# Layer 2 of a two-layer transformer: gate, low-rank and value projections as one matmul group

## The edit

- `wv` joins `ga` as one operand of 168 columns (8 gate, 32 low-rank, 128 value). The group stands in slot 4, where `ga` with 40 columns stood; the group of `wv` in slot 10 goes. Three token tiles land in X, the fourth in G0.
- VectorE reads each part in two instructions, one for each bank: the add of the gate's bias, the product that keeps the chosen expert's ranks (two copies, so four instructions), and the copy of the values. The copy moves from slot 11 to slot 6, ahead of stages 1 to 3 of the choice of the expert.
- The choice's scratch moves from X to G0. So chunk 0 of the hidden layer, which lands in G0, is begun in slot 8 and not 5, chunk 1 in slot 5 and not 6; the transposes of the low-rank part move from slot 8 to 9, the low-rank parts of chunks 0 and 1 from 9 to 10.

```diff
-        BEGUN_AT, HIDDEN_AT = {5: 0, 6: 1, 11: 2, 13: 3}, {9: (0, 1), 14: (2, 3)}
+        BEGUN_AT, HIDDEN_AT = {5: 1, 8: 0, 11: 2, 13: 3}, {10: (0, 1), 14: (2, 3)}
...
+        GV = GA + D
+        def gate_values(lo, width):
+            return [(slice(0, NT - 1), X[:, 0:(NT - 1) * GV].rearrange("p (t c) -> p t c", c=GV)[:, :, lo:lo + width]),
+                    (slice(NT - 1, NT), G[0][:, 0:GV].rearrange("p (t c) -> p t c", c=GV)[:, :, lo:lo + width])]
...
+                    pe.wait_ge(raw_ok, 2 * a.i + 1)
                     for i in range(NT):
-                        mm = pe.matmul(X[:, i * 40:(i + 1) * 40], xnT[:, i * P:(i + 1) * P], prm("ga"),
-                                       start=True, stop=True)
+                        bank, lo = (X, i * GV) if i < NT - 1 else (G[0], 0)
+                        mm = pe.matmul(bank[:, lo:lo + GV], xnT[:, i * P:(i + 1) * P], prm("ga_wv"), start=True, stop=True)
                     mm.then_inc(ga_ps, 1)
-                if k == 8 and on[1]:
+                if k == 9 and on[1]:
                     pe.wait_ge(top_chain.sem, top_chain.steps * (a.i + 1))
+                    pe.wait_ge(v_ok, a.i + 1)
...
-                if k == 10 and on[1]:
-                    pe.wait_ge(lowT_ok, a.i + 1)
-                    for i in range(NT):
-                        mm = pe.matmul(X[:, i * P:(i + 1) * P], xnT[:, i * P:(i + 1) * P], prm("wv"),
-                                       start=True, stop=True)
-                    mm.then_inc(v_ps, 1)
                 if k in BEGUN_AT and on[1]:
                     c = BEGUN_AT[k]
-                    if c < 2:
-                        pe.wait_ge(raw_ok, 2 * a.i + c + 1)
+                    if c == 0:
+                        pe.wait_ge(top_chain.sem, top_chain.steps * (a.i + 1))
+                        pe.wait_ge(v_ok, a.i + 1)
+                    elif c == 1:
+                        pe.wait_ge(raw_ok, 2 * a.i + 2)
...
-                te = lambda k: X[:, 256 + 128 * k:256 + 128 * k + NT * E1].rearrange("p (t e) -> p t e", e=E1)
+                te = lambda k: G[0][:, 256 + 128 * k:256 + 128 * k + NT * E1].rearrange("p (t e) -> p t e", e=E1)
...
-                    ch.step(tt(te(0), ga[:, :, 0:E1], prm("gate_b").rearrange("p (t e) -> p t e", e=E1), ALU.add))
+                    for tiles, logits in gate_values(0, E1):
+                        last = tt(te(0)[:, tiles, :], logits, prm("gate_b").rearrange("p (t e) -> p t e", e=E1)[:, tiles, :],
+                                  ALU.add)
+                    ch.step(last)
...
                     for lo in (0, 2 * LR):
-                        last = tt(low[:, :, lo:lo + LR].rearrange("p t (e r) -> p t e r", r=RANK),
-                                  ga[:, :, E1:40].rearrange("p t (e r) -> p t e r", r=RANK),
-                                  chosen.unsqueeze(3).to_broadcast([P, NT, E1, RANK]), ALU.mult)
+                        for tiles, ranks in gate_values(E1, LR):
+                            n = tiles.stop - tiles.start
+                            last = tt(low[:, tiles, lo:lo + LR].rearrange("p t (e r) -> p t e r", r=RANK),
+                                      ranks.rearrange("p t (e r) -> p t e r", r=RANK),
+                                      chosen[:, tiles, :].unsqueeze(3).to_broadcast([P, n, E1, RANK]), ALU.mult)
...
                     if k == 6 and on[1]:
+                        if past(4 * (a.i - 2)):
+                            dve.wait_ge(av_ps, 4 * (a.i - 2))
+                        for tiles, values in gate_values(GA, D):
+                            last = nc.vector.tensor_copy(V[:, a.par, tiles, :, 0:DH],
+                                                         values.rearrange("p t (h d) -> p t h d", d=DH))
+                        last.then_inc(v_ok, 1)
                         for stage in range(1, 4):
                             top1(a, stage)
-                    if k == 11 and on[1]:
-                        dve.wait_ge(v_ps, a.i + 1)
-                        if past(4 * (a.i - 2)):
-                            dve.wait_ge(av_ps, 4 * (a.i - 2))
-                        nc.vector.tensor_copy(V[:, a.par, :, :, 0:DH],
-                                              X[:, :].rearrange("p (t h d) -> p t h d", t=NT, d=DH)).then_inc(v_ok, 1)
```

More of the change, by code:

```diff
@@ L48 @@
 ]
+GA = E1 + E1 * RANK
 PARAMS1 = [
-    ("wq", D), ("wk", D), ("wv", D), ("wo", D),
-    ("ga", E1 + E1 * RANK), ("gate_b", NT * E1), ("wi", HID), ("wi_b", NC), ("wof", HID),
+    ("wq", D), ("wk", D), ("wo", D), ("ga_wv", GA + D), ("gate_b", NT * E1), ("wi", HID), ("wi_b", NC), ("wof", HID),
     ("wo_b", S),
@@ L719, in layer1 @@
         set_ok, dset_ok, rstd_ok, xn_ok = sem("set_ok"), sem("dset_ok"), sem("rstd_ok"), sem("xn_ok")
-        xT_ps, xT_ok, q_ps, k_ps, rope_ok, v_ps, v_ok = (sem("xT_ps"), sem("xT_ok"), sem("q_ps"), sem("k_ps"),
-                                                         sem("rope_ok"), sem("v_ps"), sem("v_ok"))
+        xT_ps, xT_ok, q_ps, k_ps, rope_ok, v_ok = (sem("xT_ps"), sem("xT_ok"), sem("q_ps"), sem("k_ps"),
+                                                         sem("rope_ok"), sem("v_ok"))
         raw_ok, swap_in = sem("raw_ok"), [sem("q_swap_in"), sem("k_swap_in")]
@@ L1186, in general @@
                     if i == c == 0:
-                        pe.wait_ge(v_ok, seq.i + 1)
+                        pe.wait_ge(lowT_ok, seq.i + 1)
                     mm = pe.matmul(X[:, i * P:(i + 1) * P], hid[:, c, i * P:(i + 1) * P],
@@ L1247, in top1 @@
                 ch, tt = top_chain, nc.vector.tensor_tensor
-                te = lambda k: X[:, 256 + 128 * k:256 + 128 * k + NT * E1].rearrange("p (t e) -> p t e", e=E1)
+                te = lambda k: G[0][:, 256 + 128 * k:256 + 128 * k + NT * E1].rearrange("p (t e) -> p t e", e=E1)
                 chosen = picked[:, :].rearrange("p (t e) -> p t e", e=E1)
                 per_t = best[:, :].unsqueeze(2).to_broadcast([P, NT, E1])
-                ga = X[:, 0:NT * 40].rearrange("p (t c) -> p t c", c=40)
                 if stage == 0:
@@ L1401, in layout1 @@
         "wq": v["L1_attn_Wq"].T, "wk": v["L1_attn_Wk"].T,
-        "wv": v["L1_attn_Wv"].T, "wo": v["L1_attn_Wo"].T,
-        "ga": np.concatenate([v["L1_ffn_gate_W"], A]).T, "gate_b": tiled(v["L1_ffn_gate_b"], NT),
+        "wo": v["L1_attn_Wo"].T,
+        "ga_wv": np.concatenate([v["L1_ffn_gate_W"], A, v["L1_attn_Wv"]]).T, "gate_b": tiled(v["L1_ffn_gate_b"], NT),
         "wi": v["L1_ffn_wi_W"].T, "wi_b": v["L1_ffn_wi_b"].reshape(NC, P).T, "wof": chunks(v["L1_ffn_wo_W"].T),
```

## What the kernel has to compute

```python
xn = layernorm(x)
q, k, v = rotary(xn @ Wq.T), rotary(xn @ Wk.T), xn @ Wv.T           # 16 heads of 8
attn = softmax(causal(q @ k.T * 8**-0.5)) @ v @ Wo.T
logits = xn @ gate_W.T + gate_b                                    # 8 experts
e = argmax(logits)                                                 # the first of the largest
ffn = relu(xn @ wi.T + wi_b + (xn @ A[e].T) @ B[e].T) @ wo.T + wo_b # 512 hidden, rank 4
x = x + attn + ffn
```

## Where the time went without the edit

| | |
|---|---|
| time, median of 3 runs | 1242.28 us (1240.97 to 1244.28) |
| profiled execution, its own time | 1251.47 us |
| its span | 1249.4 us |
| TensorE matmul busy | 1095.5 us, 88% |
| VectorE busy | 768.8 us, 62% |
| ScalarE busy | 592.4 us, 47% |
| GpSimd busy | 501.7 us, 40% |
| chain that ended last | TensorE 43%, DMA 8%, VectorE 7% |
| TensorE busy, 800 to 850 us | 49.12 of 50 us, granted clock 1.00 |

### Profiler output for the unedited kernel

How to read it: one execution, slowest core, us unless ns; L and a number is a source line. 1 busy time by engine, 2 the same in 40 slices (tenths; PEclk the granted TensorE clock), 3 DMA queues, 4 the chain that set the end, 5 groups by cost and what they waited for, 6 DMA issues and landing times.

```text
span 1249.4 us, 25227 instructions
## 1 busy us (share of the span) xinstructions
PE 1095.5 (88%) x10142; PEld 662.9 (53%) x10158; DVE 768.8 (62%) x1605; ACT 592.4 (47%) x818; POOL 501.7 (40%) x476
## 2 busy tenths in 40 slices
PE   2999999999996557999998999999989989987774
PEld 1576766767765324545555555554545555544332
DVE  2767778678674146766766667676666666655400
ACT  0534344344440111665665566666555656554461
POOL 0435344353343645264364265346336236230000
PEclk9999999999999767999999999999999999998876
DMA  5000000000000233333542543453353453351111
GB/s 191 18 9 18 9 18 9 10 18 10 1 1 6 58 75 86 79 100 89 126 109 84 122 110 96 119 129 105 89 113 91 110 123 96 96 114 36 45 63 53
DMA packets 83179, 88.49 MB, mean 71 GB/s; under 512 B 11495, under 2 KB 65784, under 8 KB 82936
## 3 DMA queue, kind: packets, MB, share of 16 engines
q1 hardware_dynamic: 63912, 56.86, 20.2%
q10 hardware_dynamic: 19152, 30.04, 7.5%
HBM read 43.28 MB, written 34.41 MB: 62 GB/s over the span
## 4 chain that ended last, share of the span: by engine, by line
PE 43%; DMA 8%; DVE 7%; issue 3%; ACT 3%; POOL 3%; SPq 0%; ACTq 0%; POOLq 0%
PE l_AVB L1110 11%; PE l_MB L1050 8%; DMA l_heads<-head_rows 6%; PE l_G L1165 5%; PE l_TB L1093 4%; PE l_X L1188 3%; PE l_MB L1068 3%; DVE l_negmax L1234 3%; PE l_TB L1068 2%; DVE l_negmax L1236 2%; ACT l_E L980 2%; PE l_G L1136 1%; PE l_G L1138 1%; PE l_X L1156 1%; PE l_X L1145 1%
## 5 line engine op out<-in xcount | busy, mean ns | idle before, releaser
L980 ACT ACTIVATE l_E<-l_TB 128x1024 f32<-128x1024 f32 x310 | 317.6, 1024 | 290.7 <-PE l_TB L1068 290.7
L1234 DVE TENSOR_REDUCE l_negmax<-l_MB 128x2 f32<-128x1024 f32 x124 | 151.1, 1218 | 115.1 <-PE l_MB L1068 115.1
L1050 PE MATMUL l_MB<-l_K,l_Q 48*128 48x512 bf16 x992 | 124.3, 309 | 69.0 <-DVE l_negmax L1234 36.0
L1236 DVE TENSOR_REDUCE l_negmax<-l_MB 128x2 f32<-128x768 f32 x124 | 118.7, 958 | 91.1 <-PE l_MB L1068 91.1
L1110 PE MATMUL l_AVB<-l_E,l_V 128*16 128x512 f32 (+3 forms) x2048 | 162.7, 462 | 2.9 <-ACT l_E L980 2.9
L908 POOL TENSOR_SCALAR l_mparts<-l_negmax 128x64 bf16<-128x64 f32 x16 | 6.2, 388 | 349.0 <-DVE l_negmax L1239 349.0
L1050 PEld LDWEIGHTS l_MB<-l_K,l_Q 48*128 48x128 bf16 x992 | 33.9, 94 | 199.0 <-DVE l_negmax L1234 66.0
L1093 PE MATMUL l_TB<-l_Q,l_K 51*128 51x512 bf16 x992 | 122.1, 304 | 8.1 <-ACT l_E L980 8.1
L1110 PEld LDWEIGHTS l_AVB<-l_E,l_V 128*16 128x16 f32 x2048 | 55.4, 100 | 97.1 <-issue 77.0
L884 POOL TENSOR_TENSOR l_rope<-l_rope,consts_sb 128x1024 f32<-128x1024 f32 x32 | 75.3, 2352 | 64.9 <-DMA l_rope<-l_rope 64.9
L1068 PE MATMUL l_MB<-l_mask_qk,l_identb 64*128 64x128 bf16 x620 | 95.1, 231 | 0.0
(11 more groups left out here) (180 smaller groups left out, 2272.3 us busy)
## 6 DMA issues: line engine op xcount, KB each, us to landing
head_rows<-l_avs ACTq DMA_DIRECT2D x64, 256.0 KB, 2.1
qk_parts<-l_parts SPq DMA_DIRECT2D x32, 384.0 KB, 4.4
l_Q<-qk_parts SPq DMA_DIRECT2D x192, 64.0 KB
l_K<-qk_parts SPq DMA_DIRECT2D x192, 64.0 KB
l_rope<-l_rope SPq DMA_DIRECT2D x64, 128.0 KB, 2.0
resid<-x SPq DMA_DIRECT2D x16, 256.0 KB, 2.8
l_heads<-head_rows ACTq DMA_DIRECT2D x16, 256.0 KB, 6.4
l_normed<-recip_rows ACTq DMA_DIRECT2D x16, 256.0 KB, 3.3
```

What stands on the lines that cost most here:

```text
L980: nc.scalar.activation(E[:, buf, 1024 * n:1024 * n + 1024], banks[:, :, :].rearrange("p b c -> p (b c)"), ACT.Exp, scale=SCALE).then_inc(e ...
L1050: pe.matmul(banks[:, h % 2, lo:lo + w], Q[rows, m.par, g, qt * P:w], K[rows, m.par, g, 0:w], start=i < 2, stop=False, skip_group_check=True)
L1234: last = red(negmax[:, m.par, 3, h:h + 2], banks[:, :, :], AX.X, ALU.max, negate=True)
L1236: red(negmax[:, m.par, 2, h:h + 2], banks[:, :, 0:384], AX.X, ALU.max, negate=True)
```

## On the chip

New time over old: 1.0446, so slower.

The changed kernel takes 1298.29 us (median of 4 runs, 1292.08 to 1300.97) against 1241.62 us for the kernel before (1240.40 to 1244.28): 4.5% slower, ratio 1.0446, interval 1.0402 to 1.0490. The profiled execution of after took 1296.43 us, its span is 1294.3 us against 1249.4. A ratio is taken over the executions within 1.5% of the fastest of the same kernel, so it can differ from the ratio of two medians.

What follows compares the result with a forecast made beforehand. A slot ends when both TensorE's work in order and the loop of maxima and VectorE's reduction are done; slot 4's +0.45 and slot 7's +0.3 us gave +0.75 a turn, +10 in fourteen, taken as +8: 1250 us, range 1238 to 1260.

Steps and rivals of the forecast that it cites:

- 1.1 us of new work against 0.8 us of slack: VectorE ahead of slot 7's reduction: value copy 0.68 us and more, split products about 0.3, against 0.8 us before slot 8.
- The 0.3 us itself: Slot 7: loss forecast each turn as VectorE's new work ahead of the reduction exceeds the slack before slot 8.
- the sum: All slots of a steady turn: +0.75 us a turn, +10 us in fourteen turns, taken as +8.
- A slot that loses TensorE work gets no shorter: Steady turn: slot 6 loses its chunk but stays at VectorE's floor; slot 10 trades 1.16 us for about 1.0, stays near 1.95.
- The other outcome that the prediction named, 1233 us: Whole kernel: VectorE waits mostly hidden, TensorE's order the limit, slots 6 and 10 return 0.7 us a turn; faster by over 0.3%: 0.20.
- Slot 4 was over-sized: Slot 4: 0.88 us plus 1.52 for the group of 168 columns gives 2.40, longer by 0.45 us.
- held by its value products: Slots 11 and 12: slot 11 is rid of the copy, but slot 12's value products hold it, so nothing comes back.
- A part may vanish in waits for transfers: Later in the turn: transfer waits may absorb part of the +10 us, so +8 is taken.
- the 10 us that the prediction had for everything: Whole change: +0.75 us a turn over fourteen turns, before the cut to +8.

## Review

### Why the prediction was wrong

The prediction said 1250 us, 1238 to 1260; it had the sign and not the size: 1298.29 us against 1241.62.

- **Main cause of the measured outcome: the value copy in slot 6 waits for the value products of slot 7.** The prediction counted the copy as VectorE work alone: with the split products 1.1 us of new work against 0.8 us of slack, so 0.3 us lost in each turn of 20 slots. That step failed, as it put the copy's wait at nothing. The copy overwrites the buffer of the sequence three older, whose last value products TensorE makes in slot 7 of the same turn, and the diff carries that wait (for `av_ps`) along. In slot 11 it was over before it was asked for; in slot 6 it lasts 3.2 us in each of 13 turns (41.5 us in all), and slot 7's reduction stands behind it. Slot 7 goes from 2.99 to 6.29 us. Put alone on the kernel before, the wait took it to 1300.00 us, a ratio of 1.0436, against 1.0446 for the whole change. When VectorE asks for the attention heads, for its reciprocal, three slots later, so that it no longer waits for their transfer at the turn's end, the changed kernel takes 1295.87 us with the copy's wait and 1231.03 with a fourth value buffer, which removes it: 64.8 us.
- **The 0.3 us itself did not come.** With the copy's wait removed, slot 7 takes 3.00 us against 2.99: the new work ahead of its reduction delays it by 0.79 us and not 1.1, within 0.83 us of slack.
- **The clock behind the wait was not in the sum.** After the 3.2 us of idle TensorE (read in one turn of the trace) the granted clock is 0.56 to 0.59 for about 4 us, and a chunk that took 1.12 us takes 2.07. Slots 8 and 9 lose 0.95 and 0.30 us a turn. Without the wait they take 1.80 and 1.95 us as before, though slot 8 has the chunk. Of the price of the wait with the transfer wait gone, 42.6 us lie in slot 7 and 20.9 in slots 8 and 9 (13 turns).
- **"A slot that loses TensorE work gets no shorter" held.** Slot 6 lost a chunk, slot 10 traded a group of products for the low-rank parts, and they stayed at 1.95 and 1.96 us. The other outcome that the prediction named, 1233 us because these slots give time back, did not come.
- **Slot 4 was over-sized:** +0.45 us forecast, +0.26 measured; the group of 168 columns lasted 1.41 us and not 1.52.
- **Slot 12 "held by its value products" was wrong by a little:** it loses 0.32 us, slot 11 0.14, since two reads by ScalarE moved next to its copy of the heads, and the exponential that frees the score banks comes late.
- **"A part may vanish in waits for transfers" held in direction:** slots 18, 19 and 0 gave back 1.48 us a turn, 19 us in 13 turns, in these two traces; that of the kernel before is of an execution some 10 us over its median, so the figure may be high. What was not foreseen is that the same waits can also grow. With the copy's wait removed by a fourth buffer and nothing else altered, the kernel still took 1275.03 to 1301.86 us, ratio 1.0281, as the wait for the heads' load rose from 33.2 to 50.3 us (in 650 us of the trace of the longest execution). In the three kernels that asked for the reciprocal three slots later, that wait was gone (0.4 us in one of them); there the change without the copy's wait costs 13.9 us (1231.03 against 1217.14). That this is near the 10 us that the prediction had for everything is luck: the 0.69 us a full turn are mainly 0.27 in slot 4 and 0.45 in slots 11 and 12, with 0.01 in slot 7, and not 0.45 in slot 4 and 0.3 in slot 7.

So the price of the copy's wait depends on what else is in the turn: 64.8 us where nothing else waits, and much less where removing it only exposes the transfer wait.

### What to carry to other kernels

When an operation moves to an earlier slot, its waits move with it: list every semaphore that it waits for and look up in the timeline when, in the same turn, that count is reached, above all for buffers that are reused. On an engine that runs its program in order, a wait of the moved operation is paid by whatever stands behind it. Where two waits in one loop can hide each other, undoing one tells little; take the other out of all the kernels first, and then compare.

### What the runs showed that was not expected

- Asking for a transfer's result later, by moving VectorE's reciprocal of the denominators three slots later with every load that feeds it where it was, made the kernel before 2.9% faster (1217.14 us, ratio 0.9712), and its four executions lay within 3.2 us (1215.99 to 1219.10), while those of the kernel before beside it spread over 18 us (1241.45 to 1259.83). In this kernel the scatter went with the transfer wait; the changed kernel with the same late reciprocal still spread over 9 us (1289.35 to 1298.65).
- VectorE's reciprocal waits for the load of the attention heads, issued on ScalarE's queue, while twelve loads of K go out on SyncE's. That wait does not grow steadily with the lead of K's loads: from issue to use it is shortest where the heads go first (down to 4.1 us), longest with K some 2.4 to 5.5 us ahead (up to 11.0 us), and short again with K 8 us ahead or more (4.1 to 6.8 us). A shift of 0.7 us in the turn can therefore cost more than 0.7 us: with the fourth buffer alone the turn's end took 11.35 us against 8.52, in the trace of the longest execution.
